# Who makes the rounded copy of a gelu: from two ScalarE activations to one activation and a VectorE copy in a float32 mixture of experts

## The chip, the cores and the metric

The kernel runs on 1 core of one Trainium2 chip. The metric is the device time of one execution in microseconds (us), the median over several runs. Engines are named as the profile names them: PE is TensorE's matmul, PEld its weight load, DVE is VectorE, ACT is ScalarE, POOL is GpSimd, SP is SyncE. SBUF is the on-chip memory, PSUM the accumulator memory that matmuls write (8 banks of 128 x 512 float32 here).

## The reference

Input x has 8 sequences of 256 tokens, 128 features. Six stages follow each other, each added to x: a top-2 mixture of experts with exact gelu (called A below), a second-order linear attention, A again, a mixture with tanh-gelu (B), a causal attention with rotary embedding, B again. The change touches only B:

```python
def _mlp(x, w1, b1, w2, b2):
    h = jax.nn.gelu(jnp.einsum('bsd,di->bsi', x, w1) + b1)
    return jnp.einsum('bsi,id->bsd', h, w2) + b2
...
h = jax.nn.gelu(jnp.einsum('bsd,edi->bsei', x, ew1) + eb1)
all_outputs = jnp.einsum('bsei,eid->bsed', h, ew2) + eb2
...
return x + _mlp(x, sh_w1, sh_b1, sh_w2, sh_b2) + moe_out
```

D is 128, the hidden size I is 512 (4 features of 128), and there are 8 experts plus a shared one: 9 passes over all 2048 tokens. Every expert is computed for every token and weighted; `moe_out` is the weighted sum.

## The kernel before, in words

`macaron` calls the six stages one after another; `mixture_block` is A and B. Float32 precision is kept with split operands: a value is stored as a rounded part of type fp32r (`hi`) and the remainder (`lo`), and each product is three matmuls, hi x hi, lo x hi, hi x lo.

The tokens are cut into NC = 4 groups of 512 columns. For B a pass `n` (0 is the shared expert, 1 to 8 the others) runs over the groups k = 0 to 3, and for each there is
- an up group, `up` (L388, L389, L390): for each of 4 features three matmuls of 128x512 into one of the PSUM banks 4 to 7, taken in turn. It waits on s_gelu until the gelu of the tile four before has been read out.
- gelus, in `step` (L529, L530): ACT reads the bank twice, once into `hid` (float32) and once into `hhi` (fp32r, the rounded copy), both with Gelu_apprx_tanh and the expert's bias. Only the second raises s_gelu.
- subtractions, in `low` (L244): DVE makes `hlo` = `hid` - `hhi`, and raises s_lo.
- a down group, `down` (L400, L401, L402): PE waits until all 4 subtractions of the group are done, then runs 12 matmuls into bank 0 or 1 and raises s_down.
- a weigh, `weigh` (L688; L682 in n = 0 and 1): DVE multiplies the down bank with the token's weight row into `part` (or copies it to `kept` or `acc`), and raises s_part.
- an add (L341): POOL adds `part` into `acc`.

`hid`, `hhi`, `hlo` are double buffered by k. The order of work is written out by hand, one instruction stream per engine, with counted semaphores. PE does up(n, k) and then down(n, k-1), so the gelus and subtractions of a group have one up group and one down group of time before PE wants them. DVE does the four subtractions of group k and then weigh(n, k-1), which waits for down(n, k-1).

POOL has two further jobs in SBUF. For each expert, `split` (L278 to L293) makes hi and lo parts of the weights: five operations; split(n+1) is placed ahead of add(n), and its weights come by a DMA from the SP queue that waits for s_down of the pass but one before. And some passes have extra adds: in the add of n = 2 two for each k (L307, L314), of n = 3 one (L319), of the last two (L325, L327). An add of pass n runs while PE and DVE work one group further on. ACT also copies the token weight rows out of PSUM (L510), two pairs per pass. In n = 0 and 1 DVE has the router's small operations (L594 to L662) between its groups. After the last pass the sum is transposed back (L440) and added to x.

In A the rounded copy is made by ACT from `hid` (L536), after DVE has multiplied gate and up (L674). Layer norm's scaling `xr` (L122) runs on DVE at the head of each stage; POOL's first two splits lie beside it.

Of the kernel before, what the change touches and what calls it, by code (L numbers as in the profile page):

```python
# [20 lines left out]
ACT = mybir.ActivationFunctionType  # L21
# [125 lines left out]
def mixture_block(nc, g, tag, kind, weights, out=None):  # L147
# [10 lines left out]
    A = kind == "A"  # L158
# [6 lines left out]
    with ExitStack() as c:  # L165
        def sb(name, shape, dt=F32):
            return c.enter_context(nc.sbuf_tensor(f"{tag}_{name}", shape, dt))

        def sem(name):
            return g["sem"](f"{tag}_{name}")  # L170
# [19 lines left out]
        hid = [sb(f"hid{i}", [P, NF, W512]) for i in range(2)]  # L190
        hhi = [sb(f"hhi{i}", [P, NF, W512], F32R) for i in range(2)]
# [21 lines left out]
        s_gelu = sem("s_gelu")  # L213
        s_gu = sem("s_gu")
        s_hhi = sem("s_hhi")
        s_lo = sem("s_lo")
        s_down = sem("s_down")
# [12 lines left out]
        def banks(n):  # L230
            return QF * feats(n)

        def feats(n):
            return 0 if isinstance(n, int) and n == 0 else NC * NF0 + (n - 1) * (NC * NF)

        def low(engine, n, k):

            first = isinstance(n, int) and n == 0
            nf = NF0 if first else NF
            if not (first and k < 2):  # L240
                engine.wait_ge(s_down, 4 * n + k - 1)
            for m in range(nf):
                engine.wait_ge(s_hhi if A else s_gelu, feats(n) + nf * k + m + 1)
                engine.tensor_tensor(hlo[k % 2][:, m, :], hid[k % 2][:, m, :], hhi[k % 2][:, m, :].bitcast(F32),  # L244
                                     ALU.subtract).then_inc(s_lo, 1)

        @block.sync
        def _(sp):
            def load(n, i):
                sp.dma_start(raw[i][:], weights[bass.ds(n, 1)].rearrange("a p c -> (a p) c")).then_inc(s_raw[i], 16)  # L250

            load(0, 0)
            load(1, 1)
            with sp.Fori(2, LAST, 2) as n:

                sp.wait_ge(s_down, 4 * n - 4)
                load(n, 0)
                sp.wait_ge(s_down, 4 * n)
                load(n + 1, 1)
            sp.wait_ge(s_down, 4 * LAST - 4)  # L260
            load(LAST, 0)
            if out is not None:
                for k in range(NC):
                    sp.wait_ge(s_fin, k + 1)
                    sp.dma_start(out[:, 4 * k:4 * k + 4, :], x[:, 4 * k:4 * k + 4, :]).then_inc(s_out, 16)
                sp.wait_ge(s_out, 16 * NC)

        @block.gpsimd
        def _(pool):
# [78 lines left out]
            if A:  # L348

                for k in range(NC):  # L350
                    low(pool, 0, k)
                low(pool, 1, 0)
# [148 lines left out]
        @block.scalar  # L501
        def _(act):
            def copy_rows(at, i, ks, reuse=False):
                if reuse and ks[0] == 0:
                    act.wait_ge(s_part, at - 4)
                    if i == 1:
                        act.wait_ge(s_comb, 4 * n_first)
                for k in ks:
                    act.wait_ge(s_row, at + k + 1)
                    act.activation(wrow[i][:, k * W512:(k + 1) * W512], PS[:, 2 + k % 2, :], ACT.Copy).then_inc(s_rowc, 1)  # L510

            def step(n, i, k):
                first = isinstance(n, int) and n == 0
                nf = NF0 if first else NF
                for m in range(nf):
                    q = QF * (nf * k + m)
                    act.wait_ge(s_ring, banks(n) + q + 1)
                    src = PS[:, 4 + q % 4, :]
                    if A:
                        if m == 0 and not (first and k < 2):  # L520
                            act.wait_ge(s_gu, feats(n) + nf * (k - 1) if not (k < 2 and isinstance(n, int) and n == 1)
                                        else feats(n) - NF0 * (2 - k) + NF0)
                        act.activation(gate[k % 2][:, m, :], src, ACT.Gelu).then_inc(s_gelu, 1)  # L523
                        continue
                    if m == 0 and not (first and k < 2):
                        act.wait_ge(s_lo, feats(n) + NF * (k - 1))
                        act.wait_ge(s_down, 4 * n + k - 1)
                    bias = raw[i][:, WC - 6 + m:WC - 5 + m]
                    act.activation(hid[k % 2][:, m, :], src, ACT.Gelu_apprx_tanh, bias=bias)  # L529
                    act.activation(hhi[k % 2][:, m, :], src, ACT.Gelu_apprx_tanh, bias=bias).then_inc(s_gelu, 1)  # L530
                if A:
                    if not (first and k < 2):
                        act.wait_ge(s_down, 4 * n + k - 1)
                    for m in range(nf):
                        act.wait_ge(s_gu, feats(n) + nf * k + m + 1)
                        act.activation(hhi[k % 2][:, m, :], hid[k % 2][:, m, :], ACT.Copy).then_inc(s_hhi, 1)  # L536

            def one_pass(n, i):
                step(n, i, 0)
                copy_rows(4 * n, i, (0, 1), True)  # L540
                step(n, i, 1)
                copy_rows(4 * n, i, (2, 3), True)
                step(n, i, 2)
                step(n, i, 3)

            act_norm(act)
            step(0, 0, 0)
            step(0, 0, 1)
            act.wait_ge(s_lmax, 1)
            act.activation(ex[:], lg[:], ACT.Exp).then_inc(s_ex, 1)  # L550
            step(0, 0, 2)
            step(0, 0, 3)
            for k in range(NC):
                step(1, 1, k)
            for k in range(NC):
                act.wait_ge(s_wtr, k + 1)
                act.activation(g["wT"][:, k * W512:(k + 1) * W512], PS[0:32, 2 + k % 2, :], ACT.Copy).then_inc(s_wT, 1)
            step(2, 0, 0)
            copy_rows(0, 1, (0, 1))
            step(2, 0, 1)  # L560
            copy_rows(0, 1, (2, 3))
            copy_rows(4, 0, (0, 1))
            step(2, 0, 2)
            copy_rows(4, 0, (2, 3))
            copy_rows(8, 2, (0, 1))
            step(2, 0, 3)
            copy_rows(8, 2, (2, 3))
            with act.Fori(3, LAST - 1, 2) as n:
                one_pass(n, 1)
                one_pass(n + 1, 0)  # L570
            one_pass(LAST - 1, 1)
            one_pass(LAST, 0)

        @block.vector
        def _(dve):
# [126 lines left out]
            def one_pass(n, i, last=False):  # L702
                for k in range(NC):
                    hidden(n, k)
                    low(dve, n, k)
                    if k:
                        weigh(n, i, k - 1)
                    else:
                        weigh(n - 1, 1 - i, NC - 1)
                    if last and k > 2:  # L710
                        final(k - 3)
# [756 lines left out]
def macaron(nc, a, out, stages=6):  # L1468

    with ExitStack() as ctx:  # L1470
# [33 lines left out]
        def mixture(kind, tag, out=None):  # L1504
            mixture_block(nc, g, tag, kind, a["mix" + kind], out)
# [127 lines left out]
```

## Time and profile before

| | us |
|---|---|
| Median of 3 runs | 1632.39 |
| Lowest and highest run | 1629.28 to 1639.08 |
| Span of the profiled execution, first to last instruction | 1635.2 |
| Profiled execution's own time, measured apart from its span | not given |
| First B mixture, first gelu to the next stage | 811 to 1048 |
| Second B mixture, the same to the end | 1412 to 1635 |

The profile is of one execution; its span is 2.8 us over the median of the three runs. Rows of the trace give a start, a duration, the engine, the line of the kernel and what is written from what. A duration includes time in which an operation has started and cannot proceed. Neighbouring operations of one engine overlap a little, so the step from start to start is shorter than the duration.

### The profile page before, as it was taken

The page shows a single profiled execution, that of the slowest core. Times are in us where ns is not written, and L with a number is a line of the kernel's source. Part 1 is how long each engine was busy: PE and PEld are TensorE (multiplying, and loading weights), DVE is VectorE, ACT ScalarE, POOL GpSimd, SP SyncE. Part 2 cuts the span into 40 slices and gives each one's busy share as a digit, 9 for nine tenths or more (in the row PEclk, how much of TensorE's full clock was granted, in tenths as well). Part 3 has the DMA queues.
Part 4 walks back from the last instruction along what each step waited for, and adds up shares of the span by engine and source line. Part 5 has one row for each costly group of instructions (what it writes and reads, how often), then busy time and mean ns, then how long its engine had stood idle before and what let it go on. Part 6 is the DMA issues. An engine that isn't in the chain of part 4 may idle for free. (4 is left out here: it accounts for less than half of the span.)

```text
span 1635.2 us, 23491 instructions
## 1 busy us (share of the span) xinstructions
PE 1492.9 (91%) x7816; PEld 1099.0 (67%) x7816; DVE 1124.9 (69%) x1761; ACT 856.5 (52%) x1480; POOL 504.3 (31%) x437
## 2 busy tenths in 40 slices
PE   3899959999999968999599999689999997999998
PEld 3667738878787855677386777456666664777776
DVE  5798897566666758988877977743443434678876
ACT  3466634252534334666378888422222223788886
POOL 3287550000000033875415744500000001047454
PEclk9999979999999969999699999867777777899999
DMA  1000010000000000000000000200000000000000
GB/s 56 20 20 20 10 52 2 1 0 0 0 0 0 0 20 20 20 20 11 26 14 15 26 26 14 71 0 1 1 0 0 0 0 27 1 26 27 13 26 26
DMA packets 10387, 25.01 MB, mean 15 GB/s; under 512 B 1456, under 2 KB 4048, under 8 KB 10064
## 3 DMA queue, kind: packets, MB, share of 16 engines
q1 hardware_dynamic: 10320, 24.17, 4.5%
q8 instruction: 35, 0.57, 0.1%
q14 instruction: 32, 0.26, 0.0%
HBM read 23.12 MB, written 1.05 MB: 15 GB/s over the span
## 5 line engine op out<-in xcount | busy, mean ns | idle before, releaser
L244 DVE TENSOR_TENSOR m_hlo<-m_hid,m_hhi 128x512 fp32r<-128x512 f32 x412 | 454.3, 1136 | 94.3 <-ACT m_hhi L530 86.1
L388 PE MATMUL PS<-xhi,m_uphi 128*128 128x512 f32 x560 | 232.9, 416 | 3.6 <-DVE m_hid L674 2.7
L529 ACT ACTIVATE m_hid<-PS,m_raw 128x512 f32<-128x512 f32 x288 | 202.8, 704 | 45.0 <-PE PS L390 42.6
L389 PE MATMUL PS<-xlo,m_uphi 128*128 128x512 f32 x560 | 226.1, 404 | 0.0
L390 PE MATMUL PS<-xhi,m_uplo 128*128 128x512 f32 x560 | 225.4, 403 | 0.0
L341 POOL TENSOR_TENSOR m_acc<-m_acc,m_part 128x512 f32<-128x512 f32 x112 | 152.0, 1358 | 202.4 <-DVE m_part L688 200.0
L63 POOL MEMSET m_eps_ln<- 128x1 f32 x4 | 0.4, 99 | 672.6 <-POOLq L765 343.4
L530 ACT ACTIVATE m_hhi<-PS,m_raw 128x512 fp32r<-128x512 f32 x288 | 204.1, 709 | 0.0
L400 PE MATMUL PS<-m_hhi,m_dnhi 128*128 128x512 f32 x424 | 177.6, 419 | 15.0 <-DVE m_hlo L244 10.7
L401 PE MATMUL PS<-m_hhi,m_dnlo 128*128 128x512 f32 x424 | 168.6, 398 | 0.0
L402 PE MATMUL PS<-m_hlo,m_dnhi 128*128 128x512 f32 x424 | 168.1, 396 | 0.0
L1225 DVE TENSOR_REDUCE a_nmax<-PS 128x2 f32<-128x256 f32 (+1 forms) x128 | 71.2, 560 | 120.7 <-PE PS L1351 120.7
L388 PEld LDWEIGHTS PS<-xhi,m_uphi 128*128 128x128 f32 x560 | 108.7, 194 | 44.5 <-issue 13.3
L1161 ACT ACTIVATE a_PT<-PS 128x768 f32<-128x768 f32 x64 | 51.9, 812 | 151.8 <-PE PS L1380 151.8
L390 PEld LDWEIGHTS PS<-xhi,m_uplo 128*128 128x128 f32 x560 | 108.1, 193 | 26.6
L389 PEld LDWEIGHTS PS<-xlo,m_uphi 128*128 128x128 f32 x560 | 108.5, 194 | 23.2
L674 DVE TENSOR_TENSOR m_hid<-m_gate,PS 128x512 f32<-128x512 f32 x136 | 90.4, 681 | 45.5 <-PE PS L390 38.4
L400 PEld LDWEIGHTS PS<-m_hhi,m_dnhi 128*128 128x128 f32 x424 | 81.1, 191 | 59.9 <-DVE m_hlo L244 23.4
L536 ACT ACTIVATE m_hhi<-m_hid 128x512 fp32r<-128x512 f32 x136 | 84.1, 630 | 69.4 <-DVE m_hid L674 69.1
L523 ACT ACTIVATE m_gate<-PS 128x512 f32<-128x512 f32 x136 | 81.2, 598 | 68.8 <-PE PS L390 67.5
L845 ACT ACTIVATE h_Ahi<-h_Am 128x512 fp32r<-128x512 f32 x64 | 40.4, 631 | 131.7 <-DVE h_Am L883 131.7
L883 DVE TENSOR_TENSOR h_Am<-PS,tri 128x384 f32<-128x384 f32 x128 | 65.2, 550 | 61.0 <-PE PS L974 61.0
(261 smaller groups left out, 3065.0 us busy)
## 6 DMA issues: line engine op xcount, KB each, us to landing
m_raw<-in_mixB SPq DMA_DIRECT2D x18, 516.0 KB, 3.3
m_raw<-in_mixA SPq DMA_DIRECT2D x18, 388.0 KB, 3.1
a_spread<-in_spread SPq DMA_DIRECT2D x1, 1024.0 KB, 7.9
a_unit<-in_unit SPq DMA_DIRECT2D x1, 1024.0 KB, 8.8
out<-x SPq DMA_DIRECT2D x4, 256.0 KB, 2.4
h_wq<-in_hla_wq SPq DMA_DIRECT2D x1, 512.0 KB, 5.3
h_wk<-in_hla_wk SPq DMA_DIRECT2D x1, 512.0 KB, 6.1
h_wv<-in_hla_wv SPq DMA_DIRECT2D x1, 512.0 KB, 6.9
```

The source lines that it names most:

```text
L244: engine.tensor_tensor(hlo[k % 2][:, m, :], hid[k % 2][:, m, :], hhi[k % 2][:, m, :].bitcast(F32), ALU.subtract).then_inc(s_lo, 1)
L341: pool.tensor_tensor(acc[:, cols], acc[:, cols], part[k % 2][:], ALU.add).then_inc(s_acc, 1)
L388: pe.matmul(bank, uphi[i][:, w], g["xhi"][:, group(k)], start=True, stop=False)
L389: pe.matmul(bank, uphi[i][:, w], g["xlo"][:, group(k)], start=False, stop=False)
L390: pe.matmul(bank, uplo[i][:, w], g["xhi"][:, group(k)], start=False, stop=True).then_inc(s_ring, 1)
L400: pe.matmul(bank, dnhi[i][:, w], hhi[k % 2][:, f, :], start=f == 0, stop=False)
L401: pe.matmul(bank, dnlo[i][:, w], hhi[k % 2][:, f, :], start=False, stop=False)
L402: ins = pe.matmul(bank, dnhi[i][:, w], hlo[k % 2][:, f, :], start=False, stop=f == nf - 1)
L529: act.activation(hid[k % 2][:, m, :], src, ACT.Gelu_apprx_tanh, bias=bias)
L530: act.activation(hhi[k % 2][:, m, :], src, ACT.Gelu_apprx_tanh, bias=bias).then_inc(s_gelu, 1)
L536: act.activation(hhi[k % 2][:, m, :], hid[k % 2][:, m, :], ACT.Copy).then_inc(s_hhi, 1)
L674: dve.tensor_tensor(hid[k % 2][:, m, :], gate[k % 2][:, m, :], PS[:, 4 + q % 4, :], ALU.mult).then_inc(s_gu, 1)
```

## The change

In B, ACT computes each gelu once, into `hid`, and DVE copies it to `hhi` with rounding, ahead of the subtraction that reads both. Within a group DVE's order is copy 0, copy 1, subtraction 0, copy 2, subtraction 1, copy 3, subtraction 2, subtraction 3. ACT's wait on s_down goes, since ACT no longer writes `hhi`; DVE's own wait on s_down, at the top of `low`, stands. A is left as it is.

```diff
@@ low(engine, n, k)
             if not (first and k < 2):
                 engine.wait_ge(s_down, 4 * n + k - 1)
-            for m in range(nf):
-                engine.wait_ge(s_hhi if A else s_gelu, feats(n) + nf * k + m + 1)
+            def rest(m):
+                engine.wait_ge(s_hhi, feats(n) + nf * k + m + 1)
                 engine.tensor_tensor(hlo[k % 2][:, m, :], hid[k % 2][:, m, :], hhi[k % 2][:, m, :].bitcast(F32),
                                      ALU.subtract).then_inc(s_lo, 1)
+
+            for m in range(nf):
+                if not A:
+                    engine.wait_ge(s_gelu, feats(n) + nf * k + m + 1)
+                    engine.tensor_copy(hhi[k % 2][:, m, :], hid[k % 2][:, m, :]).then_inc(s_hhi, 1)
+                    if m:
+                        rest(m - 1)
+                else:
+                    rest(m)
+            if not A:
+                rest(nf - 1)
@@ step(n, i, k) of ScalarE
                     if m == 0 and not (first and k < 2):
                         act.wait_ge(s_lo, feats(n) + NF * (k - 1))
-                        act.wait_ge(s_down, 4 * n + k - 1)
                     bias = raw[i][:, WC - 6 + m:WC - 5 + m]
-                    act.activation(hid[k % 2][:, m, :], src, ACT.Gelu_apprx_tanh, bias=bias)
-                    act.activation(hhi[k % 2][:, m, :], src, ACT.Gelu_apprx_tanh, bias=bias).then_inc(s_gelu, 1)
+                    act.activation(hid[k % 2][:, m, :], src, ACT.Gelu_apprx_tanh, bias=bias).then_inc(s_gelu, 1)
```

## Rows read from the trace of the kernel before

**Rows 1.** The page: span, and busy time with share and instructions per engine.
```profile
span 1635.2 us, 23491 instructions
...
PE 1492.9 (91%) x7816; PEld 1099.0 (67%) x7816; DVE 1124.9 (69%) x1761; ACT 856.5 (52%) x1480; POOL 504.3 (31%) x437
```

**Rows 2.** Busy us by pass: n=1, 2, 3, 4, 8; then second mixture n=5.
```profile
844.27:869.45 25.18, 24.45 (x112) 18.83 (x111) 18.56 (x30) 21.39 (x38) 5.71 (x5) 1.00 0.07 22
869.45:899.87 30.42, 30.42 (x117) 20.57 (x116) 24.98 (x21) 25.67 (x46) 22.64 (x16) 1.00 0.07 21
899.87:924.72 24.85, 24.85 (x104) 18.69 (x103) 23.24 (x20) 21.51 (x38) 18.42 (x13) 1.00 0.09 31
924.72:948.45 23.73, 23.26 (x98) 17.61 (x97) 20.05 (x21) 20.25 (x36) 11.60 (x9) 1.00 0.04 12
...
1020.51:1043.16 22.65, 21.42 (x97) 16.65 (x95) 17.36 (x23) 15.54 (x27) 15.25 (x12) 1.00 0.00 0
...
1534.50:1558.60 24.10, 24.10 (x101) 18.38 (x100) 19.08 (x21) 21.04 (x37) 11.25 (x9) 1.00 0.07 24
```
The columns are the stretch, its length, busy time of PE, PEld, DVE, ACT, POOL with instructions, PE's granted clock, DMA share, GB/s.

**Rows 3.** Groups of instructions in the first B mixture, 811 to 1048.7 us.
```profile
L244 DVE TENSOR_TENSOR m_hlo<-m_hid,m_hhi 128x512 fp32r<-128x512 f32 x144 | 152.6, 1094 | 43.9 <-ACT m_hhi L530 43.1
L530 ACT ACTIVATE m_hhi<-PS,m_raw 128x512 fp32r<-128x512 f32 x144 | 102.0, 709 | 0.0
...
L400 PE MATMUL PS<-m_hhi,m_dnhi 128*128 128x512 f32 x144 | 59.1, 411 | 1.9 <-DVE m_hlo L244 1.9
L388 PE MATMUL PS<-xhi,m_uphi 128*128 128x512 f32 x142 | 57.9, 408 | 0.4 <-ACT m_hhi L530 0.4
```

**Rows 4.** Timeline of DVE in the linear attention, POOL at rest.
```profile
241.24 0.42 DVE L874 CAST h_xblo<-xlo 128x512 fp32r x1
241.58 0.69 DVE L899 TENSOR_TENSOR h_qklo<-h_qT,h_qkhi 128x512 fp32r<-128x512 f32 x1
242.18 0.69 DVE L899 TENSOR_TENSOR h_qklo<-h_kT,h_qkhi 128x512 fp32r<-128x512 f32 x1
```

**Rows 5.** The group of DVE's casts of 256 columns, over the span.
```profile
L660 DVE CAST m_whi<-m_wfull 128x256 fp32r<-128x256 f32 x4 | 1.2, 289 | 0.1
```

**Rows 6.** Timeline of DVE, then POOL, 904 to 933 us.
```profile
908.52 5.19 DVE L244 TENSOR_TENSOR m_hlo<-m_hid,m_hhi 128x512 fp32r<-128x512 f32 x4
...
925.39 7.45 DVE L244 TENSOR_TENSOR m_hlo<-m_hid,m_hhi 128x512 fp32r<-128x512 f32 x4 [0.66 <-ACT m_hhi L530]
...
907.41 1.74 POOL L319 TENSOR_TENSOR m_acc<-m_acc,m_wrow 128x512 f32<-128x512 f32 x1
...
911.00 1.56 POOL L319 TENSOR_TENSOR m_acc<-m_acc,m_wrow 128x512 f32<-128x512 f32 x1
```

**Rows 7.** Timeline of PE: the down group of n=4, k=1.
```profile
932.89 0.50 PE L400 MATMUL PS<-m_hhi,m_dnhi 128*128 128x512 f32 x1 [0.47 <-DVE m_hlo L244]
```

**Rows 8.** Timeline of ACT and PE at the start of pass n=0.
```profile
811.09 0.69 ACT L529 ACTIVATE m_hid<-PS,m_raw 128x512 f32<-128x512 f32 x1
811.67 0.68 ACT L530 ACTIVATE m_hhi<-PS,m_raw 128x512 fp32r<-128x512 f32 x1
...
815.88 0.50 PE L388 MATMUL PS<-xhi,m_uphi 128*128 128x512 f32 x1 [0.20 <-ACT m_hhi L530]
```

**Rows 9.** Timeline of DVE, then POOL, at the head of the stage.
```profile
794.75 11.74 DVE L122 TENSOR_SCALAR xr<-x,m_mean,m_rstd 128x128 f32<-128x128 f32 x12
...
807.02 1.10 DVE L122 TENSOR_SCALAR xr<-x,m_mean,m_rstd 128x128 f32<-128x128 f32 x4
...
796.11 0.41 POOL L278 TENSOR_TENSOR m_pick<-ones,m_raw 32x128 fp32r<-32x128 f32 x1 [3.04 <-DMA m_raw<-in_mixB]
...
804.83 1.32 POOL L293 TENSOR_TENSOR m_dnlo<-m_raw,m_dnhi 128x512 fp32r<-128x512 f32 x1
```

**Rows 10.** Busy us of two short stretches in the first A mixture.
```profile
65.00:71.00 6.00, 3.34 (x19) 2.14 (x19) 5.56 (x16) 2.51 (x6) 0.00 (x0) 1.00 0.00 0
71.00:74.40 3.40, 3.40 (x13) 2.58 (x12) 0.72 (x2) 1.96 (x4) 0.00 (x0) 0.50 0.01 2
```

## The prediction

> **What bounds the kernel now.** I read the page's first part, then the span cut into the nine passes of a mixture, then the groups and waits, then timelines. The page gives TensorE (PE) 91% of 1635.2 us, VectorE (DVE) 69%, ScalarE (ACT) 52% [rows 1]. That is an average over six stages, and the change touches two: the tanh-gelu mixtures B at about 811 to 1048 us and 1412 to 1635 us. In the first, cut at the end of each pass's last weigh, PE is busy in all of every pass from n=2 to n=7 but n=4, at full clock [rows 2]; n=5 to 7 are alike, near 24.0 us each, and of them one row stands, that of the second mixture, which repeats the first. So what counts is what can make PE wait, and that is one thing: each down group waits for s_lo, the four `hlo` subtractions of DVE. Over the stage PE waited for them 1.9 us [rows 3]. ACT has spare time too: 20 to 21 us of 24 per steady pass.
>
> How near DVE is to being late is the real question. It stood idle 43.9 us in the stage, nearly all of it waiting for the second gelu, and its 144 subtractions took 152.6 us, 1094 ns each [rows 3]. The same operation with POOL at rest takes 0.69 us, and the next starts 0.60 us later [rows 4]; 144 x 0.60 is 86, so 66 us of that busy time are something else. The timelines of DVE and GpSimd (POOL) say what: while POOL works through back-to-back SBUF operations, four subtractions take 5.19 us, and with the split of an expert's weights 7.45 us, against 4 x 0.60 + 0.08 = 2.5 [rows 6]. The two engines take turns on SBUF. A DVE operation that meets a POOL add loses about 1.1 us (5.19 - 2.5 = 2.7, for two whole POOL operations and the end of a third; the middle one, of 1.57 us, has no row here), one split costs (7.45-2.5) less about 0.6 for the add ahead of it, so 4.4 us.
>
> Between 908 and 933 us DVE hardly idles, and PE is let go late at 932.89 us [rows 6, 7]. DVE has no slack left there.
>
> **The change, part by part.**
> ACT loses 144 activations per mixture, 102 us of its work [rows 3]. None of it is on the path that ends the stage, except at the start: in pass n=0 DVE and the banks follow gelu pairs, two activations of 0.58 apart each [rows 8], while PE at full clock could fill a bank in about 3 x 0.23 = 0.70 (n=3 starts 104 matmuls in 24.85 us, 0.24 apart with the dearer row matmuls among them [rows 2]). Eight features stand between the stage's start and its router; the last bank starts at 815.88 us after a wait for the second gelu [rows 8]. Bank 4 can start when the first gelu ends, at 811.8; the first four banks, still filled at half clock, put it nearer 812.4, and four banks on that is 815.2, against 815.88 + 0.7 = 816.6. Gain: about 1.4 us per mixture. PE's waits for L530 (0.4 us) [rows 3] go with it. What is late next is DVE.
>
> The dropped wait of ACT for s_down costs and gives nothing: ACT no longer writes `hhi`, and the gelu still waits for s_lo. DVE waits for s_down already, now ahead of the copy as well; that down group ended about one group (5.6 us) earlier.
>
> DVE gains 144 copies 128x512 f32 to fp32r per mixture. The stage has no such copy; the nearest rows are a 128x512 cast in another stage, 0.42 us long with the next operation 0.34 behind it, and a f32 to fp32r cast of 256 columns at 0.29 [rows 4, 5]. Lower bound: 0.34 us each. Upper bound: what a two-input operation takes, 0.60. I take 0.34, since a cast of the same size gives it.
> The order copy 0, copy 1, subtract 0, copy 2, ... puts one operation between a copy and the subtraction that reads it, so its own wait on s_hhi is covered. What is queued behind each copy's wait for a gelu is a ready subtraction; at 0.57 us per gelu that costs at most 0.1 us a feature, and nothing where DVE is behind.
>
> Does a copy also lose its turn to POOL? One-source operations do: twelve `xr` scalings, 3.1 us of work when POOL rests (four take 1.10, so 0.25 apart), took 11.74 us beside ten POOL operations, two splits, from 796.11 to 806.15 us [rows 9]. So a copy in the wrong place waits like a subtraction. POOL's operations don't grow in number, though; what grows is the share of them that finds DVE wanting to run. Now many fall in idle time.
>
> The Trainium skill, page "SBUF — State Buffer", section "Who interferes with whom", says that GpSimd and VectorE share one port pair, taken exclusively and for the whole instruction, and that a copy or cast in a two-port mode takes it as well. By [rows 6, 9] the trace agrees. By this rule alone all of POOL's locked time is added to DVE's; by the rows 0.86 of it is ((11.74-3.1)/10.0), which changes the sum by under 2 us a pass.
>
> Sum of DVE's needs per pass, with DVE never idle: 16 x (0.60+0.34) + 4 weighs x 0.60 = 17.4 us, plus 1.1 per POOL add and 4.4 per split.
> - n=4 to 7: 4 adds and a split: 26.2 against PE's 24.0 [rows 2]: +2.2 each, +8.8. (Nine POOL operations: four adds and a split's five.)
> - n=3: 8 POOL adds, a split: 30.6 against 24.9: +5.7.
> - n=2: 12 and a split: 35.0 against 30.4: +4.6.
> - n=1: 17.4 + 4.4 + router work 2.4 = 24.2 against 25.2: nothing, but the split hits one group and makes PE wait some 2 to 3 us there, which eats the 1.4 us gained at the start. n=0 fits as well.
> - n=8: 12 features x 0.94, other work 5.2, 7 adds: 24.2 against 22.7: +1.5.
> Together 20.6 us. DVE can't use every gap: at the start of n=2 it waits about 1 us for a gelu, and the groups with two or three POOL operations lose a turn more than a mean of 1.1 says (7.0 rather than 6.6 us when I follow them one by one). I add 2.4: 23 us per mixture, 46 for both. On the span: 1635.2 + 46 = 1681. The runs' median, 1632.4, lies 2.8 below the profiled span, so I predict **1678 us**, 2.8% slower.
> Bounds: if the copies only fill idle time and lock nothing more, 49 us of copies against 44 idle leave +5, less the 1.4 at the start: +4 per mixture. If POOL's 107 us in the eight passes (worked out from [rows 2] with n=6 and 7 as n=5) lock DVE for 0.86 of their length, 92 us instead of 66, it is 5 + 26 = +31. 23 lies nearer to the second end, because the dense groups of n=2 and 3 show the full toll already.
>
> **Rivals.**
> (a) The copies fit into DVE's idle time: 43.9 us idle against 144 x 0.34 = 49 [rows 3, 4]. For it: the sums nearly match. Against: the idle time lies mostly outside n=3, which has 1.6 of its 24.85 us [rows 2]. Mechanism: DVE's whole lead over the down group (about 2.4 us a group) would have to carry it through n=2 and 3. Time: 1632.4 + 2 x 4 = 1640, not measurably slower; it decides if the locked time stays at 66 us.
> (b) ACT's relief gives more than I credit: only PE waits that exist can go, 1.9 + 0.4 + 1.4 us, twice: 1625 at best, within 1%. To be faster than that would need matmuls to run faster.
> (c) DVE late makes PE wait, and PE's clock falls. At 65 to 71 us PE was busy 3.34 of 6.00 us, and the next 3.4 us were granted 0.50, that is 1.2 GHz instead of 2.4 [rows 10]. In n=2 to 4 I expect waits of 3 to 5 us. Each such stretch costs 3.4 x 0.5 = 1.7 us of matmul work, unless DVE is later still and covers it. Six per mixture: +20, so 1698.
> (d) The copy runs at one element a step, 0.60 us: 16 x 0.26 = 4.2 us in each of about 7 tight passes, 29 per mixture, so 1737. Against: [rows 4, 5].
>
> **How the numbers follow.** Forecast 0.63 (its own range 1652 to 1692), (a) 0.13, (b) beyond 1% 0.03, (c) 0.16, (d) 0.05. A measurement of this kernel tells about 1% from no change. Slower by over 1% (above 1648.7) is the forecast, (c) and (d), less a bit of the forecast's lower wing: 0.83. Within 1%: 0.14. Faster: 0.03. The range 1637 to 1710 leaves out (d), (b) and part of the tails.
>
> **What would show it.** In the profile after: DVE busy over 90% in passes n=2 to 7 (now 82 to 85% in n=2 and 4, 94% in n=3); no wait of DVE for ACT in n=2 and 3; PE's wait of L400 for `m_hlo` grown from 1.9 to some 20 us per mixture, the longest where a split meets the second feature group; copies with a minimum of 0.43 us and a mean near 0.8; subtractions' mean little changed; n=3 longest in growth; ACT's busy time 200 us less. Wrong it would be if passes keep their lengths while DVE is busier (rival a), if copies alone take 0.69 (d), or if the clock row shows 0.5 inside a mixture (c).

## The result and the profile after

The kernel after the change takes 1680.62 us (median of 4 runs, 1674.98 to 1689.68), the kernel before 1635.74 us (median of 4, 1629.28 to 1640.93). The ratio is 1.0273 with a 95% interval of 1.0229 to 1.0318: slower by 44.9 us (the kernel before had three runs when the prediction was made, and stands 3.35 us higher with its fourth). The profiled execution is the longest of the four, 1689.68 us with a span of 1687.9: 52.7 us over the span before, of which 25.7 and 22.4 lie in the two B mixtures and 5.1 in the attention stage, where no instruction changed; what runs ahead of them was 0.6 us shorter.

The page of the kernel after, span and busy time by engine; it answers to [rows 1]:

```profile
span 1687.9 us, 23475 instructions
...
PE 1509.9 (89%) x7816; PEld 1110.4 (66%) x7816; DVE 1235.5 (73%) x2049; ACT 711.8 (42%) x1192; POOL 529.9 (31%) x437
```

DVE has 288 instructions more and ACT 288 fewer. ACT's busy time falls by 145 us, DVE's grows by 111, and nothing on this line explains a longer kernel: no engine is at its limit over the span. The passes show it. Cut at the end of each pass's last weigh, the first B mixture after the change, n=1 to n=8, columns as in [rows 2]:

```profile
843.33:870.75 27.42, 24.61 (x106) 18.86 (x106) 24.19 (x45) 12.07 (x20) 5.64 (x5) 0.94 0.02 8
870.75:905.95 35.20, 34.30 (x128) 22.76 (x129) 33.35 (x37) 20.03 (x34) 22.22 (x16) 1.00 0.09 31
905.95:936.03 30.08, 25.03 (x98) 19.16 (x97) 29.27 (x38) 12.83 (x21) 20.45 (x13) 0.89 0.05 18
936.03:963.10 27.07, 24.15 (x90) 18.44 (x91) 25.24 (x36) 10.40 (x17) 10.85 (x9) 0.87 0.00 1
963.10:989.35 26.25, 25.34 (x107) 19.30 (x106) 24.68 (x36) 13.97 (x23) 14.42 (x9) 1.00 0.10 32
989.35:1015.26 25.91, 24.19 (x102) 18.37 (x101) 25.69 (x36) 12.75 (x21) 14.32 (x9) 1.00 0.07 22
1015.26:1041.16 25.90, 24.19 (x102) 18.37 (x101) 25.48 (x37) 13.09 (x21) 14.32 (x9) 1.00 0.02 9
1041.16:1068.25 27.09, 22.33 (x93) 16.98 (x91) 21.28 (x35) 8.67 (x14) 18.72 (x12) 0.94 0.00 0
```

And n=3, n=7 and n=8 of the second:

```profile
1520.96:1549.23 28.27, 23.12 (x90) 17.55 (x89) 28.27 (x37) 10.99 (x18) 18.24 (x12) 0.94 0.03 7
...
1628.31:1654.21 25.90, 24.19 (x102) 18.38 (x101) 25.69 (x36) 13.07 (x21) 14.32 (x9) 1.00 0.02 7
1654.21:1682.34 28.13, 23.32 (x93) 17.64 (x91) 23.54 (x31) 8.65 (x14) 15.77 (x12) 0.88 0.03 10
```

The columns to read are those of PE and of DVE. Before, PE filled its passes and DVE had 3.7 to 5 us to spare in n=4 to 7 [rows 2]. Now in n=6 and 7 DVE is busy in 25.5 to 25.7 of 25.9 us, and PE has the gap. In n=3 of the second mixture DVE is busy in all of 28.27 us.

Groups of the first B mixture, 811 to 1073 us, answering to [rows 3]:

```profile
L244 DVE TENSOR_TENSOR m_hlo<-m_hid,m_hhi 128x512 fp32r<-128x512 f32 x144 | 117.8, 838 | 0.0
L250 DVE CAST m_hhi<-m_hid 128x512 fp32r<-128x512 f32 x144 | 103.5, 735 | 14.3 <-ACT m_hid L539 14.1
...
L411 PE MATMUL PS<-m_hhi,m_dnhi 128*128 128x512 f32 x144 | 62.6, 435 | 18.3 <-DVE m_hlo L244 18.3
...
L352 POOL TENSOR_TENSOR m_acc<-m_acc,m_part 128x512 f32<-128x512 f32 x28 | 54.6, 1949 | 76.4 <-DVE m_part L697 75.9
```

PE's wait for the subtractions was 1.9 us and is 18.3. DVE's idle time ahead of this work was 43.9 us and is 14.3. The copy alone is a short thing, 0.41 us at the least, but 0.735 us on average; the rest is time in which it waits for POOL.

Where PE waits most is where a split meets the group k=1 of n=3. DVE's timeline, then POOL's, then the down group behind it; it answers to [rows 6, 7]:

```profile
905.88 1.85 DVE L250 CAST m_hhi<-m_hid 128x512 fp32r<-128x512 f32 x2
907.65 2.88 DVE L244 TENSOR_TENSOR m_hlo<-m_hid,m_hhi 128x512 fp32r<-128x512 f32 x1
910.45 1.50 DVE L250 CAST m_hhi<-m_hid 128x512 fp32r<-128x512 f32 x1
911.87 1.74 DVE L244 TENSOR_TENSOR m_hlo<-m_hid,m_hhi 128x512 fp32r<-128x512 f32 x1
913.54 1.48 DVE L250 CAST m_hhi<-m_hid 128x512 fp32r<-128x512 f32 x1
914.94 1.28 DVE L244 TENSOR_TENSOR m_hlo<-m_hid,m_hhi 128x512 fp32r<-128x512 f32 x2
```

```profile
907.95 1.03 POOL L299 TENSOR_TENSOR m_uphi<-m_raw,ones 128x512 fp32r<-128x512 f32 x1
908.94 1.03 POOL L301 TENSOR_TENSOR m_dnhi<-m_raw,ones 128x512 fp32r<-128x512 f32 x1
910.05 1.61 POOL L303 TENSOR_TENSOR m_uplo<-m_raw,m_uphi 128x512 fp32r<-128x512 f32 x1
911.63 1.44 POOL L304 TENSOR_TENSOR m_dnlo<-m_raw,m_dnhi 128x512 fp32r<-128x512 f32 x1
```

```profile
916.28 0.80 PE L411 MATMUL PS<-m_hhi,m_dnhi 128*128 128x512 f32 x1 [5.05 <-DVE m_hlo L244]
```

Each DVE operation gets through between two POOL operations, whether it is a copy or a subtraction: a copy of 0.41 us lasts 1.50. Four copies and four subtractions take 10.3 us, from 905.88 to 916.2, and PE stands for 5.05.

### The profile page after: what moved, and what is told of

The parts are those of the page before. It is cut to its first block and busy times, and to the rows that moved or that the text cites. A ratio compares the mean times of both kernels' runs of the same rounds, so it can differ in the third digit from the quotient of the medians.

```text
span 1687.9 us, 23475 instructions
## 1 busy us (share of the span) xinstructions
PE 1509.9 (89%) x7816; PEld 1110.4 (66%) x7816; DVE 1235.5 (73%) x2049; ACT 711.8 (42%) x1192; POOL 529.9 (31%) x437
## 5 line engine op out<-in xcount | busy, mean ns | idle before, releaser
L244 DVE TENSOR_TENSOR m_hlo<-m_hid,m_hhi 128x512 fp32r<-128x512 f32 x412 | 382.1, 949 | 6.6 <-ACT m_hhi L545 4.8
L539 ACT ACTIVATE m_hid<-PS,m_raw 128x512 f32<-128x512 f32 x288 | 196.2, 689 | 179.7 <-PE PS L401 176.4
L352 POOL TENSOR_TENSOR m_acc<-m_acc,m_part 128x512 f32<-128x512 f32 x112 | 183.9, 1642 | 224.9 <-DVE m_part L697 222.3
L250 DVE CAST m_hhi<-m_hid 128x512 fp32r<-128x512 f32 x288 | 213.9, 759 | 21.1 <-ACT m_hid L539 20.6
L411 PE MATMUL PS<-m_hhi,m_dnhi 128*128 128x512 f32 x424 | 182.5, 430 | 51.9 <-DVE m_hlo L244 47.5
L412 PE MATMUL PS<-m_hhi,m_dnlo 128*128 128x512 f32 x424 | 173.0, 408 | 0.0
L413 PE MATMUL PS<-m_hlo,m_dnhi 128*128 128x512 f32 x424 | 172.4, 407 | 0.0
L521 ACT ACTIVATE m_wrow<-PS 128x512 f32<-128x512 f32 x144 | 78.2, 594 | 59.7 <-PE PS L421 40.7
## 6 DMA issues: line engine op xcount, KB each, us to landing
out<-x SPq DMA_DIRECT2D x4, 256.0 KB, 2.4
```

The source lines that it names most:

```text
L250: engine.tensor_copy(hhi[k % 2][:, m, :], hid[k % 2][:, m, :]).then_inc(s_hhi, 1)
L352: pool.tensor_tensor(acc[:, cols], acc[:, cols], part[k % 2][:], ALU.add).then_inc(s_acc, 1)
L411: pe.matmul(bank, dnhi[i][:, w], hhi[k % 2][:, f, :], start=f == 0, stop=False)
L412: pe.matmul(bank, dnlo[i][:, w], hhi[k % 2][:, f, :], start=False, stop=False)
L413: ins = pe.matmul(bank, dnhi[i][:, w], hlo[k % 2][:, f, :], start=False, stop=f == nf - 1)
```

## The experiments

The theory: the copies take DVE's needs over what PE leaves it, and it takes turns with POOL, so that the sum and the place of POOL's work decide. "Stage" below is one B mixture; before they last 255.3 and 255.8 us, after 281.0 and 278.2; each is the time between the first memsets of two neighbouring stages, the last up to the end of the span. The stretches by pass are cut as above.

**Half of the copies.** Features 1 and 3 are copied by VectorE; ScalarE makes the second gelu of 0 and 2 as before.

```diff
-                    engine.tensor_copy(hhi[k % 2][:, m, :], hid[k % 2][:, m, :]).then_inc(s_hhi, 1)
...
+                if m % 2 == 1:
+                    engine.tensor_copy(hhi[k % 2][:, m, :], hid[k % 2][:, m, :]).then_inc(s_hhi, 1)
+                if m:
+                    rest(m - 1)
```

> Two of four features are copied by VectorE, the other two get their rounded copy from a second gelu as before. Theory (VectorE and GpSimd take turns, VectorE becomes the bound once its needs pass TensorE's time): needs per pass fall by 8 x 0.34 = 2.7 us, to 23.5 in n=4 to 7 against 24.0, so nothing is lost there; n=3 keeps +2.9, n=2 +1.8, n=8 none: about 5 us per mixture, 1646 us. Rival (each copy costs the kernel its share, 288 copies for 45 us): half of the loss, 1658 us.

1669.26 us, ratio 1.0205 (1.0172 to 1.0238). Both expectations were wrong: half of the copies cost about three quarters of the loss (33.5 of 44.9 us). The passes say why. Pass n=6 of the first mixture, and the down group behind its split:

```profile
977.55:1002.86 25.31, 24.20 (x101) 18.39 (x101) 21.78 (x28) 16.35 (x29) 10.63 (x9) 1.00 0.07 22
```

```profile
987.37 0.50 PE L413 MATMUL PS<-m_hhi,m_dnhi 128*128 128x512 f32 x1 [1.11 <-DVE m_hlo L245]
```

DVE idles 3.5 of 25.3 us, and PE waits 1.1 us all the same. So a sum over the pass is not enough: POOL's five split operations fall on one group, which is late, while the spare time lies in the other three. Every subtraction but the last of a group also stands behind the wait for the next feature's gelu here, as in the kernel after, while ScalarE still makes pairs for half of the features; a run below takes that order back.

**ScalarE makes the copy too.** One gelu into `hid`, then a Copy activation from `hid` into `hhi`, one feature behind; VectorE as before.

```diff
-                    act.activation(hhi[k % 2][:, m, :], src, ACT.Gelu_apprx_tanh, bias=bias).then_inc(s_gelu, 1)
...
+                    act.activation(hid[k % 2][:, m, :], src, ACT.Gelu_apprx_tanh, bias=bias).then_inc(s_gelu, 1)
+                    if m:
+                        act_copy(n, k, m - 1)
...
+                act.activation(hhi[k % 2][:, m, :], hid[k % 2][:, m, :], ACT.Copy).then_inc(s_hhi, 1)
```

> ScalarE computes each gelu once and also makes the rounded copy, from hid in SBUF; VectorE as before. Theory: only VectorE's copies cost time, so this stays within 0.4% of before, 1630 to 1641 us. Rival (the loss comes from the changed hand-over: one gelu, an extra wait between it and the copy, the copy read from SBUF): a good part of the 45 us shows here too, 1650 or more.

1636.8 us, ratio 1.0004 (0.9978 to 1.0029). In the total, computing the gelu once and reading the copy from SBUF costs nothing that can be told; the stages last 256.0 and 256.8 us. It is a sum of two effects, though. The first pass gains 2.5 us (30.6 us from the first gelu, 33.2 before), and the later hand-over of the rounded copy costs some: PE waits 1.5 us for a subtraction in n=3 and 0.4 in each of n=5 to 7, which take 24.5 to 24.7 us.

```profile
967.78:992.39 24.61, 24.17 (x102) 18.35 (x101) 18.03 (x21) 20.27 (x37) 11.68 (x9) 1.00 0.07 22
```

That is far from the 26 us of the kernel after. What costs the 45 us is who makes the copy.

**Splits left out, in the kernel after and in the kernel before.** Four of a split's five operations take 8 columns instead of 512 for the experts 2 to 8, so the weights of earlier experts are used on.

```diff
+                U, D = UP, NF * P
+                if not A and not (isinstance(n, int) and n < 2):
+                    U = D = 8
...
-                    pool.tensor_tensor(uphi[i][:], src, one.to_broadcast([P, UP]), ALU.mult).then_inc(s_split, 1)
+                    pool.tensor_tensor(uphi[i][:, 0:U], src, one.to_broadcast([P, U]), ALU.mult).then_inc(s_split, 1)
```

> The kernel after, but for experts n = 2 to 8 of the B mixtures GpSimd's four split operations take 8 columns instead of 512 (the weights of earlier experts are used on: a part of the computation is left out). Theory (taking turns with GpSimd is what makes VectorE too slow): needs per pass fall by about 4.4 us, to 21.8 in n=4 to 7 against 24.0; left are n=3 with +1.4, n=2 with 0, n=8 with +1.5: about 3 us per mixture, 1640 us. Rival (VectorE's own 49 us of copies per mixture are the loss, GpSimd plays no part): stays near 1680.

1644.35 us, ratio 1.003 (1.0013 to 1.0048).

> The same left out of the kernel before, as the control of the run without splits after the change. Theory: TensorE bounds the passes already, so only its short waits for a subtraction behind a split go: 1632 to 1635 us. Rival (the splits cost TensorE time in some other way, say through its clock or SBUF): 1620 or less.

1633.84 us, ratio 0.9973 (0.9953 to 0.9993). With the splits the change costs 44.9 us, without them 1644.35 - 1633.84 = 10.5. The first of the two still makes all 288 copies, so VectorE's own time for them does not make the loss by itself; it takes GpSimd's work beside it. A pass n=6 of the kernel after without splits:

```profile
967.62:991.53 23.91, 23.91 (x102) 18.47 (x101) 20.94 (x37) 12.66 (x21) 7.69 (x9) 1.00 0.07 22
```

PE is busy throughout again. What is left sits in the passes with extra adds: n=8 (27.1 and 28.0 us against 22.65 in the kernel before without splits), n=2 (32.2 against 30.4) and n=3 (25.8 and 24.6 against 23.5).

**Splits spread between the adds,** to tell burst from sum: pick, uphi and dnhi ahead of the first add, uplo behind it, dnlo behind the second.

```diff
                 for k in range(NC):
...
                     pool.tensor_tensor(acc[:, cols], acc[:, cols], part[k % 2][:], ALU.add).then_inc(s_acc, 1)
+                    next(parts, None)
```

> As the half run (features 1 and 3 copied by VectorE), but in the B mixtures GpSimd's split of experts 4 to 8 is spread: three operations ahead of the first add, one behind the first, one behind the second. Theory from the half run (TensorE waits for the one group that the split's five operations fall on, about 1.1 us in each of n=4 to 7, though VectorE idles 3.5 us elsewhere in the pass): these waits go, passes fall from 25.2 to 24.0 us, n=3 gains 1 to 2; 10 to 12 us in all, 1658 us. Rival (the sum over a pass counts, and half the copies lose their time by something other than the burst): stays at 1669.

1667.61 us, ratio 1.0184 (1.0157 to 1.0211): by the total, the rival. By the passes, neither: PE's waits behind the split are gone in n=5 to 7, which take 24.6 to 24.9 us, but the up group of the next pass now waits 0.5 to 0.85 us for the split's last operation, which I had put too late. A new wait took the place of part of the old one.

> As the spread half run, and TensorE's up group no longer waits for the split's last operation (dnlo); the down group that reads it does. In the spread half run the waits behind the split were gone in n=5 to 7, but the up group of the next pass waited 0.6 to 1.0 us for dnlo. Theory: passes n=5 to 7 now come down to 24.0 to 24.2 us, from 25.3 in the half run; total 1659 to 1662 us, what is left lying in n=1, 2, 3 and 8. Rival (VectorE's sum over a pass limits half the copies too): n=5 to 7 stay at 24.9, 1667 us.

The edit against the spread half run:

```diff
-                    pe.wait_ge(s_split, n * SPLIT + SPLIT)
+                    pe.wait_ge(s_split, n * SPLIT + (SPLIT if A else SPLIT - 1))
...
+                if k == 0 and not A:
+                    pe.wait_ge(s_split, n * SPLIT + SPLIT)
```

1657.7 us, ratio 1.0142 (1.0111 to 1.0173), 11.6 us under the half run. Pass n=6 of the second mixture:

```profile
1577.45:1601.57 24.12, 24.12 (x101) 18.36 (x101) 22.50 (x29) 16.48 (x30) 10.92 (x9) 1.00 0.08 27
```

The same copies and the same GpSimd work, and PE no longer waits in n=4 to 7: where the sum fits (22.5 of 24.1 us), the burst was what cost. Not all of the 11.6 us is the spreading: n=2, whose split is where it was, falls from 34.7 to 33.3 us in this run and not in the spread half run, so the moved wait gives something of its own. A half run with that wait moved alone was not made.

The first placing of the splits, with every copy on VectorE:

> The kernel after with the same spreading. Theory (with all copies on VectorE the pass's sum is over TensorE's time as well: 26.2 needed, 24.0 there, VectorE idles 0.2 us a pass): the toll is only moved, passes n=5 to 7 stay at 25.5 to 26 us, total 1674 to 1680. Rival (the burst alone is the cause): passes fall to 24.0, total 1662.

1701.94 us, ratio 1.0424 (1.0384 to 1.0464), slower than the kernel after. The profiled execution was the shortest of its four (1684.58; the others 1701.40, 1702.47 and 1715.22); in it n=5 to 7 take 25.1 to 26.2 us with DVE busy in all but 0.1 to 0.7 us of five of the six, and the mixtures last 280.9 and 278.0 us, as in the kernel after. So with all copies on VectorE moving the toll gives nothing: nearly all of PE's waits for the subtractions in n=5 to 7 give way to waits of 0.5 to 1.5 us for the split's last operation, which this run, as the spread half run, has its up group wait for. Why three executions took some 17 to 31 us more than the profiled one has not been settled.

**GpSimd's extra adds left out** (n=2, 3 and 8), kernel after:

```diff
+            def thin(cols):
+                return cols if A else slice(cols.start, cols.start + 8)
```

> The kernel after, with GpSimd's additional operations in the adds of n=2 (two per group), n=3 (one) and n=8 (two) taking 8 columns instead of 512 in the B mixtures; that part of kept, bias and residual sums is left out for the other columns. Theory (1.1 us of VectorE's time for each such operation that meets it): n=2 falls to TensorE's 30.4 plus a wait behind the split, n=3 from 28.3 to 30.1 to about 26, n=8 from 27 to 28 to about 23.5; 11 us per mixture, 1658 us. Rival for n=8, where the growth was 4.4 to 5.5 us and 1.5 were forecast: the copies themselves delay the last groups, n=8 stays over 26 and the total at 1664 or more.

1648.65 us, ratio 1.008 (1.0049 to 1.011). n=2 falls to 29.9 us, n=3 to 26.4, and n=8, below what the kernel before needs:

```profile
1024.40:1044.99 20.59, 20.30 (x93) 15.92 (x91) 17.31 (x35) 8.67 (x14) 7.52 (x12) 1.00 0.00 0
```

The total is 9 us under the forecast of 1658. PE is busy in all but 0.3 us of n=8 here, with all copies made, so its growth hangs on the extra adds, not on the copies alone. Part of these 32 us is not the change's: the kernel before carries the extra adds in n=8 too (22.65 us), and a control of it without them was not run.

**Copies for the start only,** once with spread splits and once without. VectorE copies in the first two groups of n=0, everything else on ScalarE.

> The kernel before with two edits: VectorE makes the rounded copy only for the first two groups of pass n=0 (where ScalarE's pairs of gelus set the pace), and the splits are spread as above. Theory: 1.4 us gained ahead of each router, and TensorE's two waits of 0.5 us behind a split: 2 to 3 us per mixture, 1631 us, ratio 0.997. Rival (nothing in the start is on the path): 1636.

1642.43 us, ratio 1.0025 (1.0008 to 1.0042): over the kernel before, where a gain was expected. The waits behind the splits of n=4 to 7 are gone (23.5 to 23.9 us a pass), but PE waits 1.87 us in n=1 for a subtraction behind a split that was not spread, and in n=3, which grows by 1.3 us, 0.5 us for a subtraction and 1.1 for the split's last operation.

> The kernel before, with the copy on VectorE for the first two groups of n=0 alone, and the splits where they were. Theory: the router starts 1.4 us earlier and pass n=1 gives it back, since the split of expert 2 then meets the subtractions where TensorE wants them (in the run with spread splits that wait was 1.9 us against 0.5): within 0.3% of before, and TensorE's wait near 852 us at 1.5 to 2 us. Rival (the 1.4 us stay): 1633 us, wait at 0.5.

```diff
+                if (isinstance(n, int) and n == 0 and k < 2):
+                    engine.tensor_copy(hhi[k % 2][:, m, :], hid[k % 2][:, m, :]).then_inc(s_hhi, 1)
+                if m:
+                    rest(m - 1)
```

1648.22 us, ratio 1.0076 (1.0053 to 1.0098): slower with eight copies in each mixture, outside what I had allowed. The wait at 847.6 us was 1.9 us, as expected, but n=4 to 7 took 24.4 to 24.7 us without a copy in them. The edit had changed one more thing: each subtraction now stands behind the wait for the next feature's gelu. DVE's timeline in n=5 shows it: with gelu pairs 1.15 us apart, the third and fourth subtractions leave together.

```profile
961.33 0.69 DVE L245 TENSOR_TENSOR m_hlo<-m_hid,m_hhi 128x512 fp32r<-128x512 f32 x1 [1.55 <-ACT m_hhi L546]
962.49 0.69 DVE L245 TENSOR_TENSOR m_hlo<-m_hid,m_hhi 128x512 fp32r<-128x512 f32 x1 [0.46 <-ACT m_hhi L546]
963.65 1.29 DVE L245 TENSOR_TENSOR m_hlo<-m_hid,m_hhi 128x512 fp32r<-128x512 f32 x2 [0.46 <-ACT m_hhi L546]
```

The first feature's subtraction starts one pair late, and its lead is lost ahead of the split. The run before this one has the same order with spread splits, and its n=4 to 7 take what they took before; so the order costs there only together with the burst.

> Features 1 and 3 copied by VectorE as in the half run, but each subtraction stands right behind its own copy (or its own gelu), not behind the wait for the next feature's gelu. In the start-only run, which has that order and no copies outside n=0, passes n=4 to 7 took 24.4 to 24.7 us against 24.0 and TensorE waited 0.3 to 0.7 us in each. Theory (the half runs' loss has two parts, the queueing of a ready subtraction behind the next gelu and the copies behind the split's burst): n=5 to 7 fall from 25.3 to about 24.6 us, n=3 by about 1 us, total 1657 to 1661 us. Rival (the order costs nothing, the burst all): n=5 to 7 stay at 25.3, 1669 us.

The edit against the half run:

```diff
-                if m:
-                    rest(m - 1)
+                rest(m)
```

1665.25 us, ratio 1.0156 (1.0087 to 1.0226). n=6 and 7 fall from 25.1 to 25.4 us to 24.9, and PE's wait in them from about 1.1 to 0.75; n=2 falls by 1.4 us. But n=4 rises by about 1 us, n=5 from 25.3 to 25.8, and in n=3 PE now waits 3.9 us instead of 2.4. The order has a part in the half runs, but how large a part stays open: the total can't be told from the half run's.

**Every copy made twice,** the first into a spare tile.

```diff
+                    engine.tensor_copy(spare[k % 2][:, m, :], hid[k % 2][:, m, :])
                     engine.tensor_copy(hhi[k % 2][:, m, :], hid[k % 2][:, m, :]).then_inc(s_hhi, 1)
```

> The kernel after with every copy made twice, the first time into a spare tile that nobody reads. Theory (VectorE is the bound, and GpSimd's operations don't grow in number): 16 x 0.34 = 5.4 us more in each of n=1 to 7, some 4 in n=8 and 2 in n=0: 44 us per mixture, 1768 us; time blocked by GpSimd stays about what it was. Rival (each copy takes its own turn against GpSimd, 0.74 us as it lasts on average after the change): 11 us per pass, 1840 us or more.

1756.68 us, ratio 1.0731 (1.0697 to 1.0764): 76 us over the kernel after, for 288 more copies, 0.264 us each. A steady pass (n=6), and POOL's adds in it:

```profile
1009.08:1039.44 30.36, 25.74 (x102) 19.54 (x100) 30.36 (x54) 12.76 (x21) 20.29 (x9) 0.94 0.06 18
```

```profile
L354 POOL TENSOR_TENSOR m_acc<-m_acc,m_part 128x512 f32<-128x512 f32 x5 | 21.1, 4214 | 15.5 <-DVE m_part L699 15.4
```

DVE is busy in every microsecond, so it is the bound. The pass grew by 4.5 us, not by the 5.4 of sixteen copies at 0.34: with this denser stream DVE loses less to POOL, and POOL's adds last 4.2 us each instead.

No version that beats the kernel before came out of this: PE fills its passes there, and the waits that could go are worth a few microseconds.

## Where the prediction was right and where wrong

1678 us were forecast and 1680.62 measured; as growth, 46 us and 44.9. On the span it was 1681 and 1687.9. By its steps:

- **PE bounds the passes and DVE's subtractions are its only way to be late.** Right for the passes up to n=7: PE's wait for them went from 1.9 to 18.3 us in the first mixture. In n=8 of it PE also waits 2.0 us for an add of POOL.
- **A copy costs 0.34 us.** Right: the shortest take 0.41 with the next operation 0.34 behind, as the cast of [rows 4]. Rival (d) falls.

```profile
920.18 0.41 DVE L250 CAST m_hhi<-m_hid 128x512 fp32r<-128x512 f32 x1
920.52 0.68 DVE L244 TENSOR_TENSOR m_hlo<-m_hid,m_hhi 128x512 fp32r<-128x512 f32 x1
```

- **A copy loses its turn to POOL as well.** Right in kind, 1.50 us beside a split. The Trainium skill, page "SBUF — State Buffer", section "Who interferes with whom", says that a copy or cast in a two-port mode can contend with GpSimd, as an operation with two inputs in SBUF does. The rows after agree: 1.50 us for a copy of 0.41, 1.74 for a subtraction of 0.68.
- **The sum by pass.** In the first and second mixture measured growth was: n=4 to 7 together 9.3 and 9.2 us (forecast 8.8); n=3 5.2 and 3.4 (5.7); n=2 4.8 and 5.4 (4.6); n=1 2.2 and 1.1, n=0 -0.3 and -1.7 (together 0). These come from the windows above and the same cuts in the second mixture.
- **n=8 is the term that was mis-sized:** 1.5 forecast, 4.4 and 5.5 measured. The sum took 7 POOL operations. The timelines have nine beside the three groups of copies and subtractions, an add and two extra operations for each group, and with nine the same sum gives +3.7 (an estimate). It was also an average again, where one group decides. In the second mixture PE waits 3.90 us for the last group's subtractions, before 0.95:

```profile
1676.13 0.79 PE L411 MATMUL PS<-m_hhi,m_dnhi 128*128 128x512 f32 x1 [3.90 <-DVE m_hlo L244]
```

In the first it waits 2.47 us for them, and 2.00 for an add of POOL that lasted 4.79 us beside DVE's copies and subtractions:

```profile
1053.80 0.66 PE L451 MATMUL PS<-ident,m_acc 128*128 128x128 f32 x4 [2.00 <-POOL m_acc L352]
1062.90 0.50 PE L411 MATMUL PS<-m_hhi,m_dnhi 128*128 128x512 f32 x1 [2.47 <-DVE m_hlo L244]
```

The granted clock in n=8 is 0.94 and 0.88 besides. Without splits PE's wait of 3.9 us stays, without the extra adds it is gone. The 2.4 us that I had added for gaps in n=2 and 3 were not needed there (10.0 and 8.8 measured for 10.3), so this allowance and the small n=8 nearly cancelled: 25.7 and 22.4 us of stage for 23 forecast. The total is better than its parts.
- **Average and burst.** The sum with DVE never idle held in n=2 to 7 because DVE is in fact hardly idle there with all copies. The half run shows that it would not have held one step lower: it gave +5 us per mixture where 13.3 and 14.9 were measured. The working had named the burst for n=1 and used the average for the rest.
- **1.1 us per POOL add** is not a constant: with every copy doubled the pass grew by 4.5 us, where the added copies alone are 5.4 by the 0.34 us of one.
- **Queueing behind the next gelu, "at most 0.1 us a feature".** With one gelu per 0.57 us nothing contradicts it; with pairs the start-only run shows it to cost 0.4 to 0.7 us a pass beside an unspread split. There the pairs are what ScalarE makes in all later passes, a case that the forecast kernel has not.
- **Signs to look for.** DVE busy over 90%: 93 to 99% in n=2 to 7 of the first mixture, right. No wait of DVE for ACT in n=2 and 3: wrong, 2.7 us in the first mixture, though 6.5 before. PE's longest wait behind a split at the second feature group: right, 5.05 us. n=3 longest in growth: right of the single passes in the first mixture, wrong in the second, where n=8 and n=2 grew more. Copies near 0.8 us: 0.735, right. Subtractions' mean unchanged: wrong, 1094 to 838 ns, since the turn is now often lost by the copy ahead. ACT 200 us less: wrong, 145, or 0.50 us for each activation gone and not its 0.709. Part of that is overlap: the two of a pair start 0.58 apart and last 0.69 [rows 8].
- **Rival (a), copies absorbed,** falls with the idle time of n=3: DVE had 1.6 us there. It would have been near the truth without the splits (10.5 us in all).
- **Rival (b), ACT's relief,** falls with the sign of the total. What it was to give, n=0 shows: 0.3 and 1.7 us, where 1.4 was forecast.
- **Rival (c), the clock,** came along with the forecast. Before, PE's clock was granted in full from n=1 to n=8 [rows 2]. Now it falls to half speed (1.2 of 2.4 GHz) within PE's wait of 5 us in n=3, which ends at 916.28, and again in n=4, towards the end of its wait of 2.9 us:

```profile
911.20:916.20 5.00, 0.03 (x1) 0.00 (x0) 5.00 (x6) 0.74 (x2) 3.54 (x3) 0.74 0.00 0
913.80:920.40 6.60, 4.12 (x10) 3.26 (x11) 6.60 (x8) 0.00 (x0) 3.60 (x3) 0.50 0.01 2
916.20:923.60 7.40, 7.32 (x23) 5.86 (x24) 7.40 (x13) 1.62 (x3) 2.85 (x3) 0.71 0.01 2
944.50:951.10 6.60, 5.80 (x14) 4.55 (x15) 6.36 (x12) 0.00 (x0) 1.30 (x1) 0.50 0.01 2
```

Over whole passes that is 0.89 and 0.87 in n=3 and n=4 of the first mixture, and 0.94 and 1.00 in the second. From n=1 to n=8 the first mixture has about 20 us at half clock, as much as the six stretches of (c), and the second about 10, though PE's waits in n=1 and n=4 are nearly the same in both (2.6 and 2.9 us, 2.6 and 2.8). So the sign that (c) named is there, and its price is not: it asked for 10 us a mixture on top of 23, and the first grew by 25.7. The first mixture is 2.8 us longer than the second. That the clock is this difference, and that late subtractions cover the rest of what it costs, as (c) allowed, is argued from the rows; no run had the clock alone changed.

## What to carry to other kernels

Before work is moved from an engine with time to spare to one whose work the busiest engine waits for, count the receiver's need group by group, with the time it loses to GpSimd on SBUF, and at the group where GpSimd's operations come in a burst; a pass's average can say "fits" where the one late group decides. A short VectorE copy is dear beside a busy GpSimd: here 0.41 us alone and 0.735 on average. When an experiment regroups a loop, look whether an operation that was ready now stands behind somebody else's wait.

## What the runs showed of the hardware that I had not expected

POOL can be kept out for long. At 923.42 us an add started and ended 4.83 us later, while eight DVE operations started and ended beside it; alone it takes 1.3.

```profile
923.42 4.83 POOL L352 TENSOR_TENSOR m_acc<-m_acc,m_part 128x512 f32<-128x512 f32 x1 [3.71 <-DVE m_part L697]
```

Five microseconds before, an add that started at 918.43 lasted 1.28, and the subtraction that started at 918.50 lasted 1.76 instead of 0.68: there DVE waited. So neither "they alternate" nor "POOL goes first" holds everywhere; with every copy doubled POOL's adds took 4.2 us on average. What decides who goes was not found.

The attention stage, in which no instruction changed, took 331.5 us in the profile before and 336.6 after:

```profile
1047.90:1379.40 331.50, 309.33 (x1776) 196.42 (x1776) 133.87 (x289) 87.54 (x144) 6.29 (x8) 0.72 0.03 9
```

```profile
1073.00:1409.60 336.60, 316.11 (x1776) 200.61 (x1776) 133.96 (x289) 87.67 (x144) 6.29 (x7) 0.69 0.02 9
```

The granted clock alternates between its two levels in this stage, and was 0.72 in the one and 0.69 in the other. Profiles of the experiments, too, have lengths between 331.1 and 339.4 us for it, so a single profile can't show an effect of under some 8 us on the total; the stages' own lengths can.
